# Adding up the rows of 64 experts in DRAM: two sums in place of three, with three buffers of scaled rows

## Chip, cores and metric

The kernel runs on one core of one Trainium2 chip. The metric is the device time of one execution in microseconds (us); the time of a kernel is the median of several executions. Beside the timed executions there is one execution recorded by the hardware profiler. All rows come from that one.

## What is computed

The reference is a small vision tower. 32 images of 96 by 96 become 36 patches and a class token each (37 tokens of width 256), and then come four pairs of attention and feed-forward blocks. The change touches only the last block, a mixture of 64 experts. Cut to what matters:

```python
logits = x @ router_w.T
topk_w, topk_ids = jax.lax.top_k(softmax(logits), 8)
topk_w = topk_w / sum(topk_w)
x_buf[e, slot] = x[tok]
g, u = x_buf[e] @ w_gate[e], x_buf[e] @ w_up[e]
y[e] = (silu(g) * u) @ w_down[e]
routed[tok] += topk_w * y[e, slot]
out = routed + shared
```

Each token goes to 8 of 64 experts, an expert has room for 128 rows, and every token's 8 weighted result rows are summed.

## The kernel before

The tokens lie in 11 tiles of 111 rows (three images each), `M.h` being the running sum of the network in SBUF. The program is written by hand: each stage is a block with one instruction stream per engine, and semaphores set the order. The last stage is `delta_mixture3`. It first runs the fourth attention over the 11 tiles, which also routes the tokens: eight indirect DMAs per tile scatter each token's normalised row, its 64 expert weights and its number (321 words in all) into a DRAM table `slots_x` with 128 slots per expert. Then comes the loop over the 64 experts, in which the change lies.

**One expert in the loop.** SyncE (SP) loads the expert's 128 rows (`load_rows`, L2358), its gate and up weights (L2352) and its down weights (L2354) into one of `NB = 8` buffers. TensorE turns the rows (L3019), multiplies by gate and up (L3030) and later by down (L3040). ScalarE copies the turned rows (`copy_xe`, L2776), takes the sigmoid (`sigmoid`, L2783) and, in `scale_y` (L2789), multiplies the expert's result by each row's weight into a buffer `ye`. VectorE makes the two products between sigmoid and down (L2603, L2605). GpSimd (POOL) then issues one indirect DMA with an add (L2643): it adds the 128 rows of `ye`, 1 KB each, to rows of a table `sum` in DRAM, at the tokens' numbers.

**Order.** TensorE runs one expert's down product behind the next expert's gate and up, and turns the rows of the expert after that. ScalarE's stream is, for each e, `copy_xe(e+2)`, `sigmoid(e+1)`, `scale_y(e)`, in that order. POOL's stream in the loop has nothing but the adds, SP's nothing but the loads.

**The sums.** Two adds to the same table must not overlap, since both may touch a token's row. So there are `NSUM = 3` tables, `sum0` to `sum2`; expert e adds to table e mod 3, and its add waits until the add of e-3 has landed. As `ye` has as many buffers as there are tables, ScalarE's `scale_y(e)` waits for the same landing, which frees the buffer (L2788). The tables are filled with zeros long before, by three DMAs of the stage `linear_attend_experts2` (L1682).

**The ring of 8.** SP issues the loads of expert e only when the add of expert e-8 has landed (L2366), because the scatter of that add reads the tokens' numbers out of the same row buffer.

**The end.** After the loop the tables are read back in three groups of tiles (tiles 0 to 3, 4 to 7, 8 to 10), each table and group in two DMAs by bands of rows (L2375): 18 DMAs on SP, in the order in which the tables are finished (`ends_last`). VectorE adds them to `M.h` with three operations per group (L2609, L2610, L2612) and ScalarE's queue writes each group out (L2805).

The constants at the top that matter are `NSUM` (L56) and `NB, NY = 8, NSUM` (L2235).

Of the kernel before, what the change touches and what calls it, by code (L numbers as in the profile page):

```python
# [29 lines left out]
ACT = mybir.ActivationFunctionType  # L30
AX = mybir.AxisListType
ET = mybir.EngineType
ADD, SUB, MUL, MAX, MIN = ALU.add, ALU.subtract, ALU.mult, ALU.max, ALU.min

BATCH, SIDE, PATCH, CHANNELS, D = 32, 96, 16, 3, 256
# [17 lines left out]
FH = F3 // 2  # L53
SLOTS = E3 * CAP
SLOT_ROWS = SLOTS + 4 * K3 * P
NSUM = 3  # L56
LAST = BATCH * L - (T - 1) * P
TILES0 = (2 * BATCH * L - E0) // 128 + E0
TMAX0 = -(-BATCH * L // 128)
# [21 lines left out]
def spread(ap, axis, n):  # L81

    ap = ap.unsqueeze(axis)
    shape = list(ap.shape)
    shape[axis] = n
    return ap.to_broadcast(shape)
# [1519 lines left out]
def linear_attend_experts2(nc, M):  # L1606
# [6 lines left out]
    with ExitStack() as ctx:  # L1613
# [58 lines left out]
        with nc.Block(name="linear_attend_experts2") as block:  # L1672
            @block.sync
            def _(sp):
# [5 lines left out]
                sp.dma_start(slots, spread(M.zero[:, :], 1, E3)).then_inc(M.slots_cleared, 16)  # L1680
                for a in range(NSUM):
                    sp.dma_start(M.dram[f"sum{a}"][0:NTOK, :].rearrange("(t p) d -> p t d", p=P),  # L1682
# [549 lines left out]

def delta_mixture3(nc, M):

    NB, NY = 8, NSUM  # L2235
    RW = D + E3 + 1
    OUT_GROUPS = [range(0, 4), range(4, 8), range(8, T)]
    there = lambda i: 0 <= i < T
    with ExitStack() as ctx:
# [4 lines left out]
        def carve(home, parts, *shape):  # L2244
# [3 lines left out]
            if len(shape) == 1:  # L2248
# [30 lines left out]
                      for b in range(2)] for j in range(2))  # L2279
        sgs, hids = (spare[0:FH, (8 + j) * CAP:(8 + j) * CAP + 2 * P].rearrange("p (f n) -> p f n", f=2) for j in (0, 2))  # L2280
        xe = [all_rows[:, b, :] for b in range(NB)]
        ye = [M.yT_even[:, 0, b * D:(b + 1) * D] for b in range(NY)]
        eT = [sb(f"eT{b}", [128, 2, CAP]) for b in range(2)]
        got = [[M.yT_even[0:P, k, b * D:(b + 1) * D] for k in range(2)] for b in range(4)]
        sums = [home[0:P, o:o + NY * len(tiles) * D].rearrange("p (a n) -> p a n", a=NY)
                for home, o, tiles in ((wgu_all, 0, OUT_GROUPS[0]), (wgu_all, NY * 4 * D, OUT_GROUPS[1]), (M.x_all, 0, OUT_GROUPS[2]))]
# [25 lines left out]
        added = [M.indirect(f"m3_added{b}") for b in range(NY)]  # L2312
        sums_loaded, h_ready, stored = [sem(f"sums_loaded{g}") for g in range(3)], sem("h_ready"), sem("stored")
# [28 lines left out]
        EX, EGU, EY = (0, 1), (2, 3), (4, 5)  # L2342

        with nc.Block(name="delta_mixture3") as block:
# [35 lines left out]
            def _(v):  # L2380
                tt, ts, stt = nc.vector.tensor_tensor, nc.vector.tensor_scalar, nc.vector.scalar_tensor_tensor
# [215 lines left out]
                for e in range(E3):  # L2597
                    b = e % 2
# [7 lines left out]
                for g, tiles in enumerate(OUT_GROUPS):  # L2606
                    h = M.h[:, tiles[0]:tiles[-1] + 1, :].rearrange("p t d -> p (t d)")
                    v.wait_ge(sums_loaded[g], 32 * NY)
                    tt(sums[g][:, 0, :], sums[g][:, 0, :], sums[g][:, 1, :], ADD)  # L2609
                    tt(h, h, sums[g][:, 2, :], ADD)  # L2610
                    v.drain()
                    tt(h, h, sums[g][:, 0, :], ADD).then_inc(h_ready, 1)  # L2612

            @block.gpsimd
            def _(pool):
                for i in range(T):
                    n = LAST if i == T - 1 else P
                    if i >= 4:
                        pool.wait_ge(summed, i - 3)
                    for k in range(2):  # L2620
                        nc.gpsimd.indirect_dma_start(  # L2621
                            out=got[i % 4][k][0:n, :], out_offset=None, in_=M.dram["y_2"],
                            in_offset=bass.IndirectOffsetOnAxis(ap=M.y_rows[0:n, i, k:k + 1], axis=0)).then_inc(gathered[i % 4], 16)
                pool.wait_ge(M.slots_cleared, 16)
                pool.wait_ge(M.ids_loaded, 16)
                for i in range(T):
                    pool.wait_ge(idx_ready, i + 1)
                    if i >= 2:
                        pool.wait_ge(scattered[i % 2], 16 * K3 * (i // 2))
                    for k in range(K3):  # L2630
                        nc.gpsimd.indirect_dma_start(  # L2631
                            out=M.dram["slots_x"], out_offset=bass.IndirectOffsetOnAxis(ap=idx[:, i, k:k + 1], axis=0),
                            in_=rows[:, i, :], in_offset=None).then_inc(scattered[i % 2], 16)
                pool.wait_ge(scattered[0], 16 * K3 * 6)
                pool.wait_ge(scattered[1], 16 * K3 * 5)
                pool.sem_inc(dispatched, 1)

                pool.wait_ge(M.sums_cleared, 16 * NY)
                for e in range(E3):
                    pool.wait_ge(y_scaled, e + 1)  # L2640
                    if e >= NY:
                        pool.wait_ge(added[e % NY], 16 * (e // NY))
                    nc.gpsimd.indirect_dma_start(  # L2643
                        out=M.dram[f"sum{e % NY}"],
                        out_offset=bass.IndirectOffsetOnAxis(ap=xe[e % NB][:, D + E3:RW].bitcast(I32), axis=0),
                        in_=ye[e % NY], in_offset=None, compute_op=ADD).then_inc(added[e % NY], 16)

            @block.scalar
            def _(a):
# [134 lines left out]

                def scale_y(e):
                    a.wait_ge(ye_made, e + 1)
                    if e >= NY:
                        a.wait_ge(added[e % NY], 16 * (e // NY))  # L2788
                    nc.scalar.activation(ye[e % NY], M.bank[EY[e % 2]][:, 0:D], ACT.Copy,  # L2789
                                         scale=xe[e % NB][:, D + e:D + e + 1]).then_inc(y_scaled, 1)  # L2790

                copy_xe(0)
# [2 lines left out]
                for e in range(E3):  # L2795
                    if e + 2 < E3:
                        copy_xe(e + 2)
                    if e + 1 < E3:
                        sigmoid(e + 1)
                    scale_y(e)  # L2800
# [255 lines left out]
def vit_tower(nc, dram):  # L3056
    with ExitStack() as ctx:
        M = setup_memory(nc, ctx, dram)
        embed_attend_experts0(nc, M)
        end_stage(M)  # L3060
        rotary_attention(nc, M)
        release_spent(M)
        end_stage(M)
        coupling(nc, M)
        release_spent(M)
        end_stage(M)
        place_weights(nc, ctx, M, LATE)
        M.shared.close()
        linear_attend_experts2(nc, M)
        release_spent(M)  # L3070
        end_stage(M)
        delta_mixture3(nc, M)
# [134 lines left out]
```

## Time and profile before

| what | value |
|---|---|
| median of 3 executions | 1519.23 us (1517.93 to 1523.86) |
| profiled execution, its own time | 1514.95 us |
| span of the profile, first to last instruction | 1513.1 us |
| TensorE busy, share of the span | 1211.1 us, 80% |
| VectorE, ScalarE, GpSimd busy | 709.8, 559.4, 386.6 us |
| 64 adds to the sums: GpSimd busy | 99.0 us |
| first and last add issued | 1302.9 and 1488.1 us |

The span is read as time since the first instruction. The loop over the 64 experts with its adds takes up the last 210 us of it, and the time after the last add is the end described above. Around the span lie 1.85 us of the execution's own time.

### The profile page before, as it was taken

The numbers are of one execution on the slowest core, as the hardware profiler recorded it, in microseconds if no ns is written. First come the engines' busy times: TensorE is split into PE (matmuls) and PEld (weight loads), VectorE is DVE, ScalarE is ACT, GpSimd is POOL, SyncE is SP. The second block draws the span as 40 slices with busy tenths as digits, with TensorE's granted clock in tenths as the row PEclk, the third lists the DMA queues.
The fourth block names the chain that finished last, engine by engine and source line by source line (L and its number), as shares of the span: only waits on it lengthen the run. The fifth ranks groups of instructions, "written<-read, shape, count | busy, mean of one in ns | idle before, by whom it ended". The sixth has DMA issues, their size and how long they took to land. (4 is left out here: it accounts for less than half of the span.)

```text
span 1513.1 us, 21847 instructions
## 1 busy us (share of the span) xinstructions
PE 1211.1 (80%) x7258; PEld 979.3 (65%) x7258; DVE 709.8 (47%) x2019; ACT 559.4 (37%) x1488; POOL 386.6 (26%) x287
## 2 busy tenths in 40 slices
PE   3999984799998589857879829578898985799992
PEld 2888873787887366633346517357777774788882
DVE  3877763011011588833567644435666653222223
ACT  3544441233322244433433424433434431233331
POOL 0000034012212210000000070410275457345552
PEclk9999985899999799967989859869999996899996
DMA  7820014799995810000095124530032123699997
GB/s 232 260 82 1 19 32 113 262 313 301 306 311 170 280 35 1 1 0 0 1 334 164 55 64 143 138 72 11 14 85 63 43 59 80 164 286 295 298 302 176
DMA packets 136806, 210.54 MB, mean 139 GB/s; under 512 B 34678, under 2 KB 108203, under 8 KB 129400
## 3 DMA queue, kind: packets, MB, share of 16 engines
q1 hardware_dynamic: 91430, 171.76, 35.2%
q0 software_dynamic: 40064, 31.94, 11.1%
q10 hardware_dynamic: 5202, 5.45, 1.1%
q8 instruction: 59, 0.97, 0.2%
q14 instruction: 51, 0.42, 0.1%
HBM read 137.98 MB, written 70.83 MB: 138 GB/s over the span
## 5 line engine op out<-in xcount | busy, mean ns | idle before, releaser
L2631 POOL DMA_INDIRECT slots_x<-d_rows,d_idx x88 | 119.3, 1356 | 73.8 <-DVE d_idx L2522 47.5
L2643 POOL DMA_INDIRECT sum<-yT,d_rows x64 | 99.0, 1547 | 104.6 <-ACT yT L2789 101.0
L3030 PE MATMUL bank<-d_eT,d_wgu 128*96 128x128 f32 x1024 | 123.5, 274 | 0.8 <-ACT d_eT L2776 0.8
L1076 PE MATMUL bank<-yT,f_big 128*128 128x128 f32 x832 | 103.1, 284 | 18.8 <-DMA f_b<-in_b 18.1
L3030 PEld LDWEIGHTS bank<-d_eT,d_wgu 128*96 128x96 f32 x1024 | 116.3, 164 | 1.5 <-ACT d_eT L2776 1.4
L1076 PEld LDWEIGHTS bank<-yT,f_big 128*128 128x128 f32 x832 | 98.5, 198 | 28.4 <-DMA f_b<-in_b 27.5
L908 ACT ACTIVATE x<-bank,f_big 128x128 f32<-128x128 f32 x208 | 59.4, 368 | 144.7 <-PE bank L1076 144.7
L754 DVE TENSOR_TENSOR yT<-bank,f_b 128x256 f32<-128x256 f32 x26 | 11.0, 425 | 210.5 <-PE bank L1087 210.5
L2603 DVE TENSOR_TENSOR w_tok<-w_tok,bank 96x256 f32<-96x256 f32 x64 | 26.7, 417 | 154.7 <-ACT w_tok L2783 154.7
L1087 PE MATMUL bank<-f_big,x 128*128 128x256 f32 x416 | 93.9, 379 | 0.0
L805 POOL DMA_INDIRECT h<-yT,f_xe x26 | 40.3, 1550 | 193.2 <-DMA h<-yT,f_xe 155.6
L1087 PEld LDWEIGHTS bank<-f_big,x 128*128 128x128 f32 x416 | 77.1, 190 | 9.4
L2621 POOL DMA_INDIRECT yT<-y,y_rows x22 | 31.9, 1450 | 157.8 <-DVE h L2407 93.4
L3040 PE MATMUL bank<-d_wd,w_tok 96*128 96x256 f32 x256 | 66.0, 379 | 0.5 <-DVE w_tok L2605 0.5
L1920 POOL TENSOR_TENSOR h<-h,small 111x256 f32<-111x256 f32 x11 | 7.7, 703 | 208.0 <-DVE s_xn L1869 208.0
L2783 ACT ACTIVATE w_tok<-bank 96x256 f32<-96x256 f32 x64 | 24.3, 380 | 82.5 <-PE bank L3030 82.5
L2449 DVE TENSOR_TENSOR w_l1f<-w_l1f,bank 111x222 f32<-111x222 f32 x55 | 21.1, 384 | 67.6 <-PE bank L2872 67.6
L772 POOL TENSOR_TENSOR h<-h,f_big 111x256 f32<-111x256 f32 x11 | 7.9, 715 | 172.2 <-DVE f_big L576 137.2
L2905 PE MATMUL bank<-w_l1a,w_l3a 128*128 128x111 f32 x352 | 47.3, 293 | 0.0
L3019 PE MATMUL bank<-small,d_rows 128*128 128x128 f32 x128 | 25.6, 283 | 26.1 <-DMA d_rows<-slots_x 21.1
L3040 PEld LDWEIGHTS bank<-d_wd,w_tok 96*128 96x128 f32 x256 | 43.5, 190 | 4.4 <-DVE w_tok L2605 0.9
L2905 PEld LDWEIGHTS bank<-w_l1a,w_l3a 128*128 128x128 f32 x352 | 45.5, 210 | 0.1
(505 smaller groups left out, 2849.8 us busy)
## 6 DMA issues: line engine op xcount, KB each, us to landing
f_big<-in_w SPq DMA_DIRECT2D x26, 1028.0 KB, 8.6
f_big<-in_w SPq DMA_DIRECT2D x26, 1024.0 KB, 5.8
d_wgu<-in_gu SPq DMA_DIRECT2D x64, 384.0 KB, 5.4
d_wd<-in_down SPq DMA_DIRECT2D x64, 192.0 KB, 6.6
slots<-zero SPq DMA_DIRECT2D x9, 1161.0 KB, 10.4
slots<-zero SPq DMA_DIRECT2D x1, 10368.0 KB, 32.1
slots_x<-zero SPq DMA_DIRECT2D x1, 10272.0 KB, 48.1
d_rows<-slots_x SPq DMA_DIRECT2D x64, 160.5 KB, 4.2
```

The lines of the kernel that those rows point to most:

```text
L805: nc.gpsimd.indirect_dma_start(out=hd, out_offset=bass.IndirectOffsetOnAxis(ap=xe[j % NX][:, D + 1:RW].bitcast(I32), axis=0), in_=ye[j % N ...
L908: last = nc.scalar.activation(hid[j % 2][:, c, :], M.bank[UP[j % 2] + half][:, f * 128:(f + 1) * 128], ACT.Gelu, bias=bias[:, c:c + 1])
L1076: last = mm(M.bank[UP[j % 2] + half][:, f * 128:(f + 1) * 128], wj[:, k, c * 128:(c + 1) * 128], xeT[j % 2][:, k, :], start=(k == 0), stop ...
L1087: last = mm(M.bank[Y[j % 2]][:, 0:D], hid[j % 2][:, f, :], wj[:, f, :], start=(f == 0), stop=(f == FC - 1))
L2603: tt(hide[b], sge[b], gu[:, 0:2, :], MUL)
L2621: nc.gpsimd.indirect_dma_start(out=got[i % 4][k][0:n, :], out_offset=None, in_=M.dram["y_2"], in_offset=bass.IndirectOffsetOnAxis(ap=M.y_r ...
L2631: nc.gpsimd.indirect_dma_start(out=M.dram["slots_x"], out_offset=bass.IndirectOffsetOnAxis(ap=idx[:, i, k:k + 1], axis=0), in_=rows[:, i, ...
L2643: nc.gpsimd.indirect_dma_start(out=M.dram[f"sum{e % NY}"], out_offset=bass.IndirectOffsetOnAxis(ap=xe[e % NB][:, D + E3:RW].bitcast(I32), ...
L2905: last = mm(four(pup[half])[:, 2 * j + f, :], w[:, k, n:n + 128], x2T[:, k, :], start=(k == 0), stop=(k == 1))
L3019: last = nc.tensor.transpose(M.bank[EX[b]][:, k * CAP:(k + 1) * CAP], xe[e % NB][:, k * 128:(k + 1) * 128], ident128)
L3030: last = mm(M.bank[EGU[b]][0:FH, f * CAP:(f + 1) * CAP], wgu[e % NB][:, k, f * FH:(f + 1) * FH], eT[b][:, k, :], start=(k == 0), stop=(k = ...
L3040: last = mm(M.bank[EY[b]][:, 0:D], hide[b][:, f, :], wd[e % NB][:, f, :], start=(f == 0), stop=(f == 1))
```

## The change

There are two tables in place of three, and expert e adds to table e mod 2. Its add on POOL therefore waits for the landing of the add of e-2. The number of `ye` buffers stays three, now as a number of its own (`YB`), so that `scale_y(e)` still waits for the landing of e-3. One DMA of zeros and 6 of the 18 DMAs that read the tables back fall away, and VectorE has two operations in place of three per group.

```diff
-NSUM = 3
+NSUM = 2
...
-    NB, NY = 8, NSUM
+    NB, NY, YB = 8, NSUM, 3
...
-        ye = [M.yT_even[:, 0, b * D:(b + 1) * D] for b in range(NY)]
+        ye = [M.yT_even[:, 0, b * D:(b + 1) * D] for b in range(YB)]
...
                     v.wait_ge(sums_loaded[g], 32 * NY)
-                    tt(sums[g][:, 0, :], sums[g][:, 0, :], sums[g][:, 1, :], ADD)
-                    tt(h, h, sums[g][:, 2, :], ADD)
-                    v.drain()
-                    tt(h, h, sums[g][:, 0, :], ADD).then_inc(h_ready, 1)
+                    tt(h, h, sums[g][:, 0, :], ADD)
+                    v.drain()
+                    tt(h, h, sums[g][:, 1, :], ADD).then_inc(h_ready, 1)
...
-                        in_=ye[e % NY], in_offset=None, compute_op=ADD).then_inc(added[e % NY], 16)
+                        in_=ye[e % YB], in_offset=None, compute_op=ADD).then_inc(added[e % NY], 16)
...
-                    if e >= NY:
-                        a.wait_ge(added[e % NY], 16 * (e // NY))
-                    nc.scalar.activation(ye[e % NY], M.bank[EY[e % 2]][:, 0:D], ACT.Copy,
+                    if e >= YB:
+                        a.wait_ge(added[(e - YB) % NY], 16 * ((e - YB) // NY + 1))
+                    nc.scalar.activation(ye[e % YB], M.bank[EY[e % 2]][:, 0:D], ACT.Copy,
```

## Rows read from the trace of the kernel before

**Rows 1.** Windows view: stretch, length, engines' busy us (instructions), TensorE clock, DMA share, GB/s.

```profile
1302.00:1345.00 43.00, 42.70 (x332) 39.79 (x331) 12.58 (x31) 16.87 (x47) 23.27 (x16) 1.00 0.94 250
...
1345.00:1475.00 130.00, 125.25 (x952) 114.08 (x951) 35.89 (x86) 49.46 (x130) 66.45 (x43) 1.00 1.07 296
...
1478.00:1490.00 12.00, 8.58 (x61) 7.38 (x59) 2.51 (x6) 3.30 (x8) 7.68 (x5) 0.94 0.46 70
```

**Rows 2.** Waits, stretch 1345:1475: waiter, releaser, us in total, times, longest.

```profile
POOL sum L2643 <- ACT yT L2789: 61.7, 41, 2.9
...
PEld bank L3019 <- DMA d_wd<-in_down: 10.7, 16, 1.2
PE bank L3019 <- DMA d_wd<-in_down: 4.7, 10, 0.8
ACT yT L2789 <- DMA sum<-yT,d_rows: 3.6, 3, 1.6
...
POOL sum L2643 <- DMA sum<-yT,d_rows: 2.0, 2, 1.3
```

**Rows 3.** Timeline of POOL: start, duration, line, idle before it and its releaser.

```profile
1302.86 1.63 POOL L2643 DMA_INDIRECT sum<-yT,d_rows  x1 [16.85 <-ACT yT L2789]
1305.20 1.55 POOL L2643 DMA_INDIRECT sum<-yT,d_rows  x1 [0.71 <-ACT yT L2789]
1308.03 1.54 POOL L2643 DMA_INDIRECT sum<-yT,d_rows  x1 [1.27 <-ACT yT L2789]
...
1344.99 1.54 POOL L2643 DMA_INDIRECT sum<-yT,d_rows  x1 [1.29 <-ACT yT L2789]
...
1475.12 1.54 POOL L2643 DMA_INDIRECT sum<-yT,d_rows  x1 [1.29 <-ACT yT L2789]
...
1486.23 1.54 POOL L2643 DMA_INDIRECT sum<-yT,d_rows  x1 [1.07 <-ACT yT L2789]
1488.08 1.55 POOL L2643 DMA_INDIRECT sum<-yT,d_rows  x1 [0.30 <-issue]
```

**Rows 4.** Landing of L2643's adds: whole loop, then 1302:1345, 1345:1475, 1475:1490.

```profile
DMA to landing us min/median/max: 3.7/5.8/9.3
...
DMA to landing us min/median/max: 3.7/6.2/9.3
...
DMA to landing us min/median/max: 4.9/6.8/8.5
...
DMA to landing us min/median/max: 3.7/4.1/5.4
```

**Rows 5.** Chain that ended last, around 1345 to 1352: start, us, what.

```profile
1344.99 6.92 DMA sum<-yT,d_rows
1351.91 0.05 issue
1351.96 0.02 POOLq L2642
1351.98 0.22 issue
```

**Rows 6.** Timeline of SP, the zeros for the sums and the next row.

```profile
764.21 74.92 SPq L1682 DMA_DIRECT2D sum<-zero  x3
908.19 36.29 SPq L1690 DMA_DIRECT2D s_xe<-slots  x26
```

**Rows 7.** Chain that ended last, after the loop: start, us, what.

```profile
1486.23 5.40 DMA sum<-yT,d_rows
...
1495.82 7.46 DMA d_wgu<-sum
...
1508.77 0.96 DVE h L2612
```

**Rows 8.** Timeline of SP after the loop: start, us, line, DMAs merged.

```profile
1487.36 8.94 SPq L2375 DMA_DIRECT2D d_wgu<-sum  x12
1496.35 2.94 SPq L2375 DMA_DIRECT2D x<-sum  x6
```

## The prediction, made before the changed kernel was run

> **What bounds the kernel now.** I read the windows view first, since one average over the whole span says nothing about the loop. In the loaded part of the loop TensorE is busy for 125.25 of 130 us at full granted clock, and the DMA engines show a share of 1.07 (over 1 because packets overlap) at 296 GB/s [rows 1]. So two resources are nearly full there. Next the waits: TensorE's only idle time worth a name is 10.7 and 4.7 us until loads have landed, and POOL waits nearly always for ScalarE's scaled rows (61.7 us in 41 waits), but hardly ever for an earlier add (2.0 us in 2 waits; ScalarE 3.6 us in 3) [rows 2]. Three sums are thus enough: the rule "wait for e-3" almost never holds anybody up. POOL's timeline gives the pace. Where TensorE alone sets it, adds are 2.83 us apart (1305.20 to 1308.03); from the first add (1302.86) to the one at 1475.12, number 58, there are 58 steps in 172.3 us, 2.97 each; from 1344.99, number 15, they are 3.03 each [rows 3].
>
> The number that the change turns on is the landing of an add, counted from the start of POOL's instruction: 5.8 us at the median of all 64, 6.2 in the first stretch, 6.8 in the loaded one, and 4.1 at the end, where no loads run beside it [rows 4]. That is more than two steps of 2.83.
>
> **The change, part by part.**
>
> *The wait for e-2.* With two tables an add starts no sooner than the landing of the add two before it plus the way to POOL's start, which the chain shows as 0.05 + 0.02 + 0.22 = 0.29 us [rows 5]. Two steps therefore take at least landing + 0.29. They now take 5.67 where TensorE sets the pace and 5.94 on average up to add 58. So the wait binds as soon as the landing is over 5.4 to 5.65, and once it binds it sets the pace alone. Up to add 58 there are 29 such pairs:
> - landing 5.8: 29 x 6.09 = 176.6 us, against 172.3 now, +4.3;
> - landing 6.2: 29 x 6.49 = 188.2, +15.9;
> - the two medians as they stand, 6.2 for the first 15 steps (7.5 pairs x 6.49 = 48.7 against 42.1) and 6.8 for the 43 after them (21.5 x 7.09 = 152.4 against 130.1): +28.9, the upper end;
> - landing 3.7, the least: 3.99 a pair, no bind and +0. Should the loads also run more smoothly, TensorE's 5.67 a pair is the floor: 164.4, or -7.9, the lower end.
>
> After add 58 the landing is 4.1, and nothing binds.
>
> Which landing will it be? The long ones come from sharing the DMA engines with loads of 736 KB per expert. A late add delays SP's next load (it waits for e-8), so the change takes pressure off the engines that make the adds slow. On the other hand the same landing now releases both the next add and the next load, which start together. I take 6.0, halfway between the median over loaded and unloaded times and that of the stretch at a share of 0.94, which is nearer to it than the one at 1.07: 29 x 6.29 = 182.4, **+10.1 us**. This is an estimate from [rows 3, 4].
>
> The Trainium skill speaks on this point (DMA: Bandwidth & Descriptors, section Anatomy of one DMA): a DMA issued by GpSimd costs about 2.0 us plus its bytes at 436 GB/s, hence an estimated 2.3 us for 128 KB, and 3.8 with POOL's 1.54 before it. By that the new wait would never bind and the term would be 0. The trace agrees only where nothing else moves (3.7 at the least) and shows 6.8 under load [rows 4]. The same page (Latency and other measured facts) says that a lighter load on HBM makes the fixed cost smaller, which fits the 4.1 at the end.
>
> *Who stands behind the wait.* POOL has only adds queued, so add e+1 waits with add e; POOL's own 1.54 us are no limit at two per 6 us. ScalarE waits for the landing of e-3 as before, but that landing comes later, and behind `scale_y(e)` stand `copy_xe(e+3)` and `sigmoid(e+2)`, and behind these VectorE's products and TensorE. That is the way by which POOL's pace becomes TensorE's. SP's `load_rows(e+8)` waits for add e, with all later loads behind it. Both are consequences of the one pace and I count them once.
>
> *Zeros.* One of three DMAs falls away. SP is done with them at 839 us and its next row starts at 908 [rows 6]: 69 us of cover, 0 us. Without that cover it would be a third of 74.9.
>
> *The end.* SP issues the first reads as tables finish; after the landing at 1491.6 it has 16 of 18 left, at 0.49 us each. The 10 of them for the first two groups, 5 x 444 KB, have landed at 1503.28: 2220 KB in 11.6 us, 191 KB per us [rows 7, 8]. Now 12 DMAs are left in all: 4 x 444 KB land by 9.3 us, the last 666 KB by 12.8, at 1504.4. (By issue: the twelfth starts 11 x 0.49 later and takes 7.46, 1504.5.) VectorE then has two operations of 0.96 and is done at 1506.4, against 1508.77 + 0.96 = 1509.73: **-3.3 us**. Its ends: -1.0 if the reads land no sooner and only the last group's third operation goes; -4.9 if the reads lose a third of their 11.6 us and that operation goes too.
>
> *Sum.* +10.1 - 3.3 + 0 = +6.8, or 1521.8 on the profiled execution's 1514.95. That execution is 4.3 below the median of the runs shown, so against the median, 1519.23, it is **1526.0 us**.
>
> **The rivals.** About 0.5%, 7.6 us, is what a measurement of this kernel can tell from no change.
> - *The adds stay as slow as they are.* For it: landing of e now starts the next add and the next load in the same moment, and 6.2 was reached at a DMA share of only 0.94 [rows 1, 4]. Against it: fewer loads in flight. The place is POOL's wait for e-2, the price 29 us for each us of landing. It decides the verdict from +7.6 + 3.3 = 10.9 in the loop on, that is (172.3 + 10.9) / 29 - 0.29 = 6.03 us of landing, so the forecast lies close below that point. At the medians as they stand the time is 1519.2 + 28.9 - 3.3 = 1544.8; at 6.5, 1519.2 + 24.6 - 3.3 = 1540.5. Slower.
> - *The wait does not bind.* With two adds in flight at most and loads that come one by one, landing falls below 5.65; only the end counts: 1519.2 - 3.3 = 1515.9. For it: the landing falls to 4.1 where the share is 0.46 [rows 1, 4]. The Trainium skill's sum for one DMA, above, would give this result.
> - *The loop gets faster.* Adds and loads in even steps leave TensorE without its 15.4 us of waits for loads [rows 2]: -7.9 - 3.3, 1508.0. Against it: the wait can only delay, and the share of 1.07 stays.
>
> **How the numbers follow.** The forecast is a landing between 5.65 and 6.2, its own range 1515.9 to 1519.2 + 15.9 - 3.3 = 1531.8; chance 0.50, of which 0.35 lies below 6.03 (no measurable change) and 0.15 above it (slower). Adds that stay slow, a landing over 6.2: 0.30, slower. The wait does not bind: 0.13, no measurable change but for 0.01 with the largest gain at the end. A faster loop: 0.07. So faster 0.08, same 0.35 + 0.12 = 0.47, slower 0.15 + 0.30 = 0.45. Range: from 1514 (not binding, with 1.6 more gained at the end) to 1540 (landing 6.5), leaving out the faster loop and the top of the first rival.
>
> **What would show it.** If right: POOL's idle time before L2643 is ended by the add's own landing and no longer by ScalarE in most of its waits; the median landing is near 6.0; the step up to add 58 is near 3.14; TensorE's busy share in the loaded stretch is some 4 points lower; DMA share falls to about 1.03; the time from the landing of the last add to the last VectorE operation is some 3 us shorter. I am wrong if POOL still waits for ScalarE (no bind), if the landing stays at 6.8 (far slower), or if ScalarE's wait in L2788 stalls TensorE by more than the pace of the adds.

## The result

The changed kernel is slower: ratio to the kernel before 1.0121, 95% interval 1.0063 to 1.0178 (median 1542.87 us of 4 executions, against 1521.55). Run again (two_again), it gave 1.0092 (1.0065 to 1.0118), some 14 us. The forecast was 1526.0, +0.45%, at the edge of what can be told from no change; the first rival, adds that stay slow, had named the side.

The profiled execution (1560.06 us, span 1558.2) reaches its first add at 1332.7 us, 30 us later than before. That is not the change's: the same kernel with four buffers or with swapped waits (below) begins its adds at 1307.3 and 1308.0. So I read only what happens from the first add on. Both profiled executions of the changed kernel (this one and the 1555.03 us of two_again) are slow ones (over 1.5% above the fastest of theirs), but third_table_kept, which has the same loop and was profiled in an ordinary execution (1534.44 us), needs 199.8 us for its adds, so the loop's loss does not come from that.

The loaded part of the loop in the windows view of the changed kernel, 130 us long as in [rows 1]:

```profile
1375.00:1505.00 130.00, 118.27 (x869) 102.80 (x867) 32.77 (x79) 43.94 (x118) 61.27 (x40) 1.00 1.01 270
```

40 adds in place of 43, TensorE 5.4 points less busy, the DMA share down from 1.07 to 1.01. The waits of the same stretch, against [rows 2]:

```profile
POOL sum L2642 <- ACT yT L2788: 67.5, 39, 2.7
ACT yT L2788 <- DMA sum<-yT,d_rows: 44.3, 38, 2.1
...
PEld bank L3018 <- DMA d_wd<-in_down: 24.3, 34, 1.5
PE bank L3018 <- DMA d_wd<-in_down: 11.2, 20, 1.1
```

ScalarE now waits 44.3 us for landings (3.6 before), and TensorE's waits for late loads have more than doubled, from 15.4 to 35.5 us (the PEld row, weight loads, overlaps matmuls; TensorE's idle time in the stretch, 130 us less its busy time, is 11.7 us after 4.75, close to the PE row's 11.2 and 4.7). The first row says that POOL waits for ScalarE, as before. It misleads. Taken over all adds of the trace, 55 of the 62 that have an add two before them start 0.72 to 0.76 us after that add's landing, and their own rows had been scaled 3.4 us (median) earlier. In the kernel before 58 of 64 adds start 0.27 to 0.28 us after the end of their own scaling. The 64 adds by their line (duration in ns, starts of the first and the last), with their landing:

```profile
L2642 POOL DMA_INDIRECT sum<-yT,d_rows x64: 1544/1545/1627, 1332.7 to 1536.5; - x64
...
DMA to landing us min/median/max: 3.7/5.8/7.0
```

From the first to the last add it takes 203.8 us, 3.23 a step, where it took 185.2, 2.94, before [rows 3]. The landing has fallen (loaded median 6.8 before [rows 4], 5.8 from 1375 to 1505 now). The chain that ended last shows how one add follows the one two before it:

```profile
1395.09 5.84 DMA sum<-yT,d_rows
1400.94 0.02 issue
1400.96 0.02 ACTq L2787
1400.97 0.05 issue
1401.02 0.48 ACT yT L2788
1401.51 0.16 issue
1401.67 6.30 DMA sum<-yT,d_rows
```

Landing at 1400.93, next start at 1401.67: 0.74 us, where the prediction had 0.29. At the end SP's timeline shows 12 reads in place of 18 [rows 8]:

```profile
1537.62 7.06 SPq L2375 DMA_DIRECT2D d_wgu<-sum  x8
1544.73 1.84 SPq L2375 DMA_DIRECT2D x<-sum  x4
```

From the start of the last add to the end of the span it is 1558.2 - 1536.5 = 21.7 us, 25.0 before. Loop +18.6, end -3.3: +15.3 in this execution. In the repeat (below) it is +15.7 and -5.0, +10.7, and in third_table_kept +14.6 and -3.6, +11.0. The two ratios, 18 and 14 us, are some 3 us higher; their intervals (10 to 27 us and 10 to 18 us) hold these sums.

### The profile page after: what moved, and what is told of

It reads as the page before. It is cut to its first block and busy times, and to the rows that moved or that the text cites. A ratio compares the mean times of both kernels' runs of the same rounds, so it can differ in the third digit from the quotient of the medians.

```text
span 1558.2 us, 21838 instructions
## 1 busy us (share of the span) xinstructions
PE 1231.9 (79%) x7258; PEld 990.3 (64%) x7258; DVE 706.7 (45%) x2016; ACT 558.7 (36%) x1488; POOL 385.3 (25%) x287
## 5 line engine op out<-in xcount | busy, mean ns | idle before, releaser
L3018 PE MATMUL bank<-small,d_rows 128*128 128x128 f32 x128 | 26.9, 293 | 37.5 <-DMA d_rows<-slots_x 21.2
L2788 ACT ACTIVATE yT<-bank,d_rows 128x256 f32<-128x256 f32 x64 | 30.4, 474 | 69.1 <-DMA sum<-yT,d_rows 62.5
L2449 DVE TENSOR_TENSOR w_l1f<-w_l1f,bank 111x222 f32<-111x222 f32 x55 | 21.1, 383 | 71.8 <-PE bank L2871 71.8
L3018 PEld LDWEIGHTS bank<-small,d_rows 128*128 128x128 f32 x128 | 14.3, 142 | 56.5 <-DMA d_wd<-in_down 33.3
```

The source lines that it names most:

```text
L2449: tt(XY[i % 2][:, :, :], XY[i % 2][:, :, :], two(pXCX), SUB).then_inc(XY_ready, 1)
L2788: nc.scalar.activation(ye[e % YB], M.bank[EY[e % 2]][:, 0:D], ACT.Copy, scale=xe[e % NB][:, D + e:D + e + 1]).then_inc(y_scaled, 1)
L3018: last = nc.tensor.transpose(M.bank[EX[b]][:, k * CAP:(k + 1) * CAP], xe[e % NB][:, k * 128:(k + 1) * 128], ident128)
```

## The experiments

All twelve runs in one table; each profile is one execution. "Landing" is the median over the whole loop; "adds" is the time from the first add's start to the last one's, "step" that over 63, and "end" the time from the last add's start to the end of the span.

| run | ratio to before | landing | adds, us | step | end, us |
|---|---|---|---|---|---|
| kernel before | 1 | 5.8 | 185.2 | 2.94 | 25.0 |
| changed, first profile | 1.0121 | 5.8 | 203.8 | 3.23 | 21.7 |
| two_again | 1.0092 (1.0065 to 1.0118) | 5.8 | 200.9 | 3.19 | 20.0 |
| swap_waits | 1.0063 (1.0039 to 1.0088) | 6.2 | 199.0 | 3.16 | 21.1 |
| third_table_kept | 1.0079 (1.0053 to 1.0105) | 5.8 | 199.8 | 3.17 | 21.4 |
| three_sums_wait_2 | 1.0105 (1.0061 to 1.0148) | 5.8 | 200.6 | 3.18 | 25.8 |
| four_buffers_two | 1.0098 (1.0056 to 1.0139) | 5.8 | 199.8 | 3.17 | 21.8 |
| weights_early_two | 1.0113 (1.0056 to 1.0170) | 5.9 | 207.4 | 3.29 | 21.3 |
| no_reload_two | one execution | 3.8 | 176.8 | 2.81 | 20.8 |
| no_reload_three | one execution | 3.8 | 176.8 | 2.81 | 26.1 |
| half_load_two | one execution | 4.1 | 176.8 | 2.81 | 20.7 |
| weights_early_three | 0.9971 (0.9950 to 0.9992) | 6.7 | 179.2 | 2.84 | 25.0 |
| three_then_two | 1.0005 (0.9982 to 1.0029) | 6.3 | 191.6 | 3.04 | 21.0 |
| early_and_three_then_two | 0.9956 (0.9928 to 0.9984) | 6.5 | 182.2 | 2.89 | 21.9 |

### The change again, and where the 30 us ahead of the loop belong

Run two_again is the changed kernel itself. Run third_table_kept allocates and zeroes a third table that nobody uses:

```diff
-                for a in range(NSUM):
+                for a in range(3):
...
-                pool.wait_ge(M.sums_cleared, 16 * NY)
+                pool.wait_ge(M.sums_cleared, 16 * 3)
```

> The changed kernel once more. My theory: two steps of the loop take the landing of an add (5.8 to 6.0 us at the median) plus 0.73 us from landing to the next add's start, so a step is 3.3 us against 2.97 before, the loop is 18 us longer, the end 4 us shorter, sum +14 us or 0.9%, and the time up to the first add is the same as before. The rival, that the table layout in DRAM changed and slows earlier stages too: the first add starts some 15 to 30 us later than before, as in the one profile so far (1332.7 against 1302.9 us), and the sum is 30 us or more.

> Two sums, but the third table is still allocated and filled with zeros; nothing adds to it or reads it. My theory: the zeros are hidden and the layout does not matter, so the time is that of the changed kernel within 3 us. The rival, that the layout in DRAM or the missing zeros move earlier stages: the first add starts as early as in the kernel before and some 15 us come back.

The repeat's profile again began its adds late, at 1332.3. But its median is only 0.92% over the kernel before, so a typical execution doesn't carry those 30 us. With the third table kept the first add starts at 1311.4, and with two tables and nothing else moved in DRAM (four_buffers_two, swap_waits) at 1307.3 and 1308.0. The layout has no part in it. The ratio of third_table_kept, 1.0079, overlaps that of the repeat: the zeros are hidden, as forecast, as far as these ratios tell (some 4 us either way).

### The wait alone

```diff
-                    if e >= NY:
-                        pool.wait_ge(added[e % NY], 16 * (e // NY))
+                    if e >= 2:
+                        pool.wait_ge(added[(e - 2) % NY], 16 * ((e - 2) // NY + 1))
```

> The kernel before with three sums, but POOL waits for the landing of the add two before, as with two sums. My theory, the wait alone: the loop as in the changed kernel (3.3 us a step, +18 us), the end as before, so 4 us slower than the changed kernel and 1.2% slower than before. The rival, that two tables make the adds themselves slower: median landing and loop stay near the kernel before, within 5 us of it.

With three tables and the wait for e-2 the adds take 200.6 us, as with two tables (200.9), while the end keeps its length of before. SP's timeline of its end has the 18 reads:

```profile
1513.71 8.87 SPq L2375 DMA_DIRECT2D d_wgu<-sum  x12
1522.63 3.09 SPq L2375 DMA_DIRECT2D x<-sum  x6
```

So the loss is the wait for the add two before, and nothing else that two tables bring. The theory's 4 us between this run and the changed kernel are in the profiles (25.8 at the end against 20.0 and 21.7); the ratios, 1.0105 and 1.0092, are too close to show them.

### What stands between a landing and the next start

> Two sums with four buffers of scaled rows in place of three, so that ScalarE waits for the landing of e-4. Theory: the pace is that of the adds alone, two in flight; ScalarE's 57 us of waits only pass it on. Step 3.24 and time as the changed kernel within 3 us. The rival, that ScalarE's wait, with the copies and sigmoids behind it, is what stalls TensorE: step towards 3.0, 10 us faster than the changed kernel.

```diff
-    NB, NY, YB = 8, NSUM, 3
+    NB, NY, YB = 8, NSUM, 4
```

The chain of this run, with ScalarE out of the way:

```profile
1402.55 5.99 DMA sum<-yT,d_rows
1408.53 0.02 issue
1408.56 0.02 POOLq L2641
1408.57 0.69 issue
1409.27 5.72 DMA sum<-yT,d_rows
1414.98 0.02 issue
1415.00 0.33 SPq L2358
...
1415.37 0.50 SPq L2352
...
1415.91 5.16 DMA d_wd<-in_down
...
1421.12 0.44 PE bank L3018 x2
```

The landing wakes POOL's waiting instruction at once (L2641), and 0.69 us later the add starts: 0.73 in all. The scaled rows had long been there (their scaling ended at 1405.18). The wait list from 1345 to 1470 now names the add itself as POOL's main releaser:

```profile
POOL sum L2642 <- DMA sum<-yT,d_rows: 44.5, 22, 2.6
POOL sum L2642 <- ACT yT L2788: 22.1, 17, 1.7
```

That of the changed kernel named ScalarE: there the same landing also frees ScalarE's buffer, and its 0.48 us of scaling for a later expert happen to end 0.16 us ahead of POOL's start. ScalarE's wait is gone (1.5 us in all), and the step is the same. So ScalarE isn't needed to pass the pace on. The chain goes on by SP, whose loads wait for the add of e-8, to TensorE (L3018), and TensorE's 35.5 us of waits in the changed kernel are for loads. No run takes SP's wait away alone, so that it is the only way is read from the chain and the waits.

The same 0.29 of [rows 5] came about in this way. ScalarE's timeline of the kernel before has, for the add that starts at 1352.20:

```profile
1351.44 0.48 ACT L2789 ACTIVATE yT<-bank,d_rows 128x256 f32<-128x256 f32 x1 [0.49 <-PE bank L3040]
```

It ends at 1351.92, 0.28 before that start, and an unrelated add landed at 1351.91. I had read the way from ScalarE's semaphore to POOL as the way from a landing to POOL. No add of that trace starts sooner than 0.83 us after the landing of its own e-3.

Then the order of the two waits:

```diff
-                    pool.wait_ge(y_scaled, e + 1)
                     if e >= NY:
                         pool.wait_ge(added[e % NY], 16 * (e // NY))
+                    pool.wait_ge(y_scaled, e + 1)
```

> POOL waits for the landing after the other wait's place is swapped: first the wait for the add of e-2, then for the scaled rows. If the 0.73 us from landing to start hold preparation that could run before the wait, a different order of the two waits changes it: near 0.3 us, 29 x 0.44 = 13 us faster than the changed kernel. The rival, that 0.73 us is what a landing always costs on POOL: same as the changed kernel within 3 us, and 0.73 us again between landing and start.

The chain that ended last, in this run:

```profile
1398.43 6.34 DMA sum<-yT,d_rows
1404.76 0.27 issue
1405.03 6.82 DMA sum<-yT,d_rows
1411.85 0.27 issue
```

Now the add's own instruction carries the wait for the landing, no waiting instruction for it stands ahead, and the start follows 0.27 us after the landing (0.25 to 0.29 in 51 of 62 adds). But the landing grew by nearly as much as the start came forward (6.2 against 5.8 at the median over the loop). The adds take 199.0 us where the repeat has 200.9 and third_table_kept 199.8, and the ratio overlaps that of the repeat. The expected 13 us did not come. My theory of a landing that keeps its length, plus a way to the next start, was too simple: what stays is the time from one landing to the next. The packets of the adds' DMA queue in the traces show where the earlier start was lost. Where no load runs, the eighth row of an add moves 2.2 us after the add's start, in swap_waits as in the others. Under load, counted from the landing of e-2 (medians of adds 15 to 56), it moves after 3.9 us in the repeat, 3.8 in third_table_kept, 3.95 in four_buffers_two, and 3.9 in swap_waits too: the add starts sooner, but its rows don't.

### What sets the landing

My next theory was that an add queues behind the load that the same landing releases. To test it I meant to let the weights go ahead without waiting for the add:

```diff
+                for e in range(NB, NB + 2):
+                    sp.wait_ge(ye_made, e - NB + 1)
+                    load_weights(e)
                 for e in range(NB, E3):
                     sp.wait_ge(added[(e - NB) % NY], 16 * ((e - NB) // NY + 1))
                     load_rows(e)
-                    load_weights(e)
+                    if e + 2 < E3:
+                        sp.wait_ge(ye_made, e + 2 - NB + 1)
+                        load_weights(e + 2)
```

> Two sums, but only the rows of an expert wait for the add of e-8; its weights (576 of 736 KB) are loaded two experts ahead, when TensorE is done with the buffer. My new theory after the swapped waits (a start 0.46 us sooner, a landing 0.47 us later): an add queues behind the load that the same landing releases. Then landing falls here towards 5 us and the step from 3.24 to under 3.0. The rival, that landing follows the mean traffic alone: landing stays at 5.8 to 6.3, step 3.2, time as the changed kernel within 5 us.

The landing stayed (5.9), and the step did not shrink. But the theory is not refuted, since the edit doesn't do what I meant. SP works through its instructions in order, so `load_weights(e + 2)` still stands behind the wait for the add of e-8. SP's own waits from 1375 to 1505:

```profile
SPq L2358 <- DMA sum<-yT,d_rows: 75.5, 33, 5.5
SPq L2352 <- PE bank L3044: 2.4, 6, 0.6
```

A landing still releases a load of rows and, behind it, a load of weights, only for an expert two further on. In this run as in the changed kernel SP issues the rows 0.02 us, gate and up 0.39 and down 0.87 us (medians) after a landing. What the edit did change is that the weights come two experts earlier. The waits of the same stretch show that TensorE no longer waits for weights but for rows:

```profile
ACT yT L2793 <- DMA sum<-yT,d_rows: 82.0, 34, 5.1
...
PEld bank L3023 <- DMA d_rows<-slots_x: 14.7, 21, 2.2
```

The step stayed although the waits for weights were gone: the pace is that of the adds. To see the landing without the loads I took these away, all and then half:

```diff
-                for e in range(NB, E3):
-                    sp.wait_ge(added[(e - NB) % NY], 16 * ((e - NB) // NY + 1))
-                    load_rows(e)
-                    load_weights(e)
...
-                    pe.wait_ge(loaded[e % NB], 48 * (e // NB + 1))
+                    pe.wait_ge(loaded[e % NB], 48)
```

```diff
-                    sp.dma_start(wgu_all[:, b * 4 * F3:(b + 1) * 4 * F3],
-                                 M.dram["gu_3"][e:e + 1].rearrange("a p n -> (a p) n")).then_inc(loaded[b], 16)
+                    if e < NB:
+                        sp.dma_start(wgu_all[:, b * 4 * F3:(b + 1) * 4 * F3],
+                                     M.dram["gu_3"][e:e + 1].rearrange("a p n -> (a p) n")).then_inc(loaded[b], 16)
...
-                    pe.wait_ge(loaded[e % NB], 48 * (e // NB + 1))
+                    pe.wait_ge(loaded[e % NB], 48 + 32 * (e // NB))
```

> The changed kernel without the loads of experts 8 to 63: they run on the weights and rows of the first eight, so 56 x 736 KB of loads are left out and the sums differ. If the loads beside the adds are what makes them slow, landing falls to 3.8 us, two steps need 3.8 + 0.73 = 4.5 us, less than TensorE's 5.67, POOL waits for ScalarE again and a step is 2.83 us (178 us from add 0 to add 63 in place of 201). The rival, that two tables alone or the add itself cost that much: landing stays near 5.8 and a step near 3.2.

> Two sums without the gate and up loads of experts 8 to 63 (384 of 736 KB each are left out, so the sums differ). Theory, landing follows the traffic beside the adds: it lies between 3.8 (no loads) and 5.85 (all), about 4.8, two steps of 4.8 + 0.73 = 5.5 are just under TensorE's 5.67, and a step is 2.83 to 2.9 us. The rival, that any load running at the same time costs the whole 2 us: landing 5.5 or more, step over 3.1.

The adds of no_reload_two by their line (starts of the first and the last; what POOL's idle time before them lasted until, us and times; landing), then those of half_load_two:

```profile
L2638 POOL DMA_INDIRECT sum<-yT,d_rows x64: 1544/1544/1627, 1306.8 to 1483.6; - x64
...
  ACT yT L2784: 97.0, 63
...
DMA to landing us min/median/max: 3.6/3.8/3.9
```

```profile
L2643 POOL DMA_INDIRECT sum<-yT,d_rows x64: 1544/1545/1627, 1307.0 to 1483.8; - x64
...
  ACT yT L2789: 63.3, 45
  DMA sum<-yT,d_rows: 32.0, 16
...
DMA to landing us min/median/max: 3.6/4.1/5.6
```

Without loads every add lands within 3.6 to 3.9 us, the wait for e-2 never binds, and two sums run at TensorE's pace. With loads of 352.5 KB per expert the median is 4.1, with 736 KB 5.8. The landing follows the traffic beside it, at windows of 48, 175 and 270 GB/s in these three. The median of half_load_two hides two groups, though. Of its adds 8 to 57 every second one starts 0.73 us after the landing of the add two before, where that landing's load has just been issued, and lands in 4.8 us (median), as I had expected. The others start 1.9 us after it and land in 3.8, as without loads. So at the same mean traffic it matters what has just been released, which speaks for the queue behind the released load and against the mean traffic alone; no run tests it. The step stays at TensorE's, since 4.8 + 0.73 is under 5.67.

### The end by itself

> The kernel before, three sums, without the loads of experts 8 to 63 (the sums differ). With nothing that binds in the loop the two counts of sums differ by the end alone: loop as with two sums and no loads (176.8 us from add 0 to add 63), and 4 us more from there to the end. The rival, that the end's gain is smaller: 2 us or less.

The adds of this run by their line:

```profile
L2639 POOL DMA_INDIRECT sum<-yT,d_rows x64: 1544/1545/1627, 1311.6 to 1488.4; - x64
```

176.8 us as with two sums, and from the last add to the end of the span 26.1 us against 20.8: the smaller end is worth 5.3 us where nothing else differs, with 3.3 forecast (each from one execution).

### Versions that use what was learnt

> The kernel before, three sums, with the weights loaded two experts ahead in the same way. TensorE waits 16 us in all for late loads there; if these are late because their buffers are released by the adds, up to 8 us come back and a step goes from 2.97 to 2.85. The rival, that the DMA engines are simply full (share 1.07): no change within 3 us.

The edit to SP's loop is the one of weights_early_two, on the kernel before. This version is 0.3% faster than the kernel before: 0.9971 (0.9950 to 0.9992). In its loop TensorE is busy for 98% of the stretch at a DMA share that is even a little higher:

```profile
1375.00:1470.00 95.00, 93.47 (x722) 87.04 (x720) 27.58 (x66) 36.74 (x99) 51.01 (x33) 1.00 1.09 307
```

The DMA engines were thus not full at the 1.07 of [rows 1]. The weights of e had been held back by the landing of e-8, which does not touch them; in this version they go out behind that of e-10.

> Three sums up to expert 56 and two for the last seven, where no loads run and an add lands in 3.8 us; the third table is read back and added while the last experts still run. Theory: the loop keeps the pace of three sums and the end has that of two, 4 us less than before (ratio 0.997). The rival, that the early reading of 1.2 MB delays the last adds by as much: no gain, ratio 1.000.

```diff
+    TABLE = [e % 3 if e < 57 else (e - 57) % 2 for e in range(E3)]
...
+                sp.wait_ge(added[2], 16 * adds[2])
+                for lo, hi in BANDS:
+                    sp.dma_start(M.x[lo:hi], M.dram["sum2"][0:NTOK, :].rearrange("(t p) d -> p t d", p=P)[lo:hi]).then_inc(early_loaded, 16)
```

The rival held. The end is 4 us shorter, the last adds are later by as much or more: up to add 50 the loop takes 149 us in both kernels, up to the last add 191.6 against 185.2. POOL's timeline shows where, at the time of the 1.2 MB read:

```profile
1485.53 1.54 POOL L2653 DMA_INDIRECT sum<-yT,d_rows  x1 [1.29 <-ACT yT L2799]
1493.15 1.54 POOL L2653 DMA_INDIRECT sum<-yT,d_rows  x1 [6.08 <-ACT yT L2799]
```

> Three sums with weights loaded two experts ahead, and two sums for the last seven experts with the third table read back early. Theory: both parts add up where the last adds keep their pace: ratio to the kernel before 0.994. The rival, shown by the same end alone (its loop grew by as much as its end shrank): no more than the weights' part, 0.997.

Both edits together gave 0.9956 (0.9928 to 0.9984), the fastest kernel of the study, but its interval overlaps that of the weights' part alone. Between the theory (0.994) and the rival (0.997) it doesn't decide.

## Why the prediction was right in part

**The mechanism was right.** The wait for e-2 binds under the full loads, sets the pace (55 of 62 adds), and passes through SP to TensorE; without loads it doesn't bind (no_reload_two). Three sums with that wait show the whole loss (three_sums_wait_2). The zeros cost nothing (third_table_kept).

**The size of the loop's term was off**, +10.1 forecast up to add 58; up to there it came out at +15.2 (third_table_kept), +16.8 (two_again) and +18.9 (first profile). The step that failed is "landing + 0.29". The landing was chosen well, 6.0 against 5.8 measured. The way to POOL's start was misread: 0.73 in place of 0.29, 29 x 0.44 = 12.8 us, less 29 x 0.2 = 5.8 for the shorter landing. That gives 10.1 + 12.8 - 5.8 = 17.1, which agrees. Yet the two terms aren't independent: with a way of 0.27, nearly the prediction's, the landing was 6.2 (swap_waits). That the landing came out near 6.0 is thus in part luck. The sum for two steps, 6.29 in the prediction, is about 6.5 either way, and that sum was what a better forecast needed.

**The end** was forecast at -3.3 and came out at -3.3 in the first profile, -5.0 in the repeat, -5.3 without loads. Mis-sized, but within the stated ends of -1.0 and -4.9 or just over. That the first profile gives just -3.3 is luck: its last add took 5.4 us to land, against 4.3 before and 3.8 in the repeat. From the landing of the last add to the end of the span it is 20.8 us before and 16.3 and 16.2 in the two profiles, 4.5 less.

**The sum**: +6.8 forecast, 14 and 18 us measured. The result lies above the forecast case's own range (1515.9 to 1531.8, or +12.6 at the most); the first rival had its side right, though not its cause, since the landing did fall below 6.2. With the point of decision at a landing of 6.03, a reader who had the way right would have put it at 6.03 - 0.44 = 5.59, and both the 6.0 chosen and the 5.8 measured are over that: slower would have been the likeliest case. Chance 0.45 for slower was too little.

**The rule of the Trainium skill** (DMA: Bandwidth & Descriptors, section Anatomy of one DMA), 3.8 us with POOL's part as an estimate, is met to the tenth where no load runs (3.8 in no_reload_two), and is 2 us short under this kernel's traffic. As a reason for "the wait doesn't bind" it failed for that.

**Signs named ahead.** TensorE's busy share fell by 5.4 points (4 were named), the DMA share to 1.01 (1.03), the step rose to 3.2 (3.14), the landing was near 6. POOL's wait did not change its name in the list, and by the sign as I had put it I would have concluded that the wait doesn't bind. Wrong was also that ScalarE passes the pace on: with four buffers its wait vanished and nothing changed. And the DMA share of 1.07 was not the near-full engine that the prediction took it for (1.09 in weights_early_three). Of the 15.4 us of waits for loads that the third rival set its hopes on, only the 4.7 of the PE row was idle time of TensorE (130 - 125.25 = 4.75).

## What to carry to other kernels

Before the number of chains that run side by side is cut, compare landing plus the way to the next start with the number of chains times the step, and measure that way at a place where the landing really ended the wait, not where another semaphore came within 0.01 us of it. A latency read under load falls when the change relieves the load, but the time from landing to landing may not. Where a load waits for an event that frees only part of what it fills, split it: with three sums that gained 0.3%, while with two, where the adds set the pace, it gained nothing (1.0113). And where an engine works through its instructions in order, look up what each one still stands behind before taking a run as a test.

## What was not expected of the hardware

- On POOL the start of an indirect DMA follows a landing by 0.73 us where an instruction that waits for that landing stands ahead of it and by 0.27 us where the DMA's own instruction carries the wait (four_buffers_two, swap_waits).
- Starting an add 0.46 us sooner made it land 0.4 to 0.5 us later after its start. Its rows moved no sooner: 3.8 to 3.95 us after the landing of e-2 either way. Why is open: it may queue behind the load released by the same landing, as the two groups of half_load_two suggest, but no run parts that load from the landing.
- While 1.2 MB were read in one go, two adds came 7.6 us apart (three_then_two, 1485.53 to 1493.15; 7.25 in early_and_three_then_two, 1480.35 to 1487.60). That the read is the cause is argued from the time alone.
